# Moving three groups' last binarised FFN to the last scanned group, with early expert up products in their place

**Profiler page.** How to read it: one execution, slowest core, us unless ns; L and a number is a source line. 1 busy time by engine, 2 the same in 40 slices (tenths; PEclk the granted TensorE clock), 3 DMA queues, 4 the chain that set the end, 5 groups by cost and what they waited for, 6 DMA issues and landing times.

```text
span 1800.0 us, 35087 instructions
## 1 busy us (share of the span) xinstructions
PE 1567.8 (87%) x13496; PEld 1253.5 (70%) x13496; DVE 982.7 (55%) x2976; ACT 824.6 (46%) x2353; POOL 194.3 (11%) x319
## 2 busy tenths in 40 slices
PE   4898899686996986987788989999999999999886
PEld 3676667445855856657666668888888889988555
DVE  4679676378788787687663324444444442223102
ACT  2453454274664755655243324445444544344221
POOL 2222121100100101001210110111010100000000
PEclk8999999897997987988799759999999997899557
DMA  7000000000000000000000000000000000000000
GB/s 194 1 1 1 1 1 1 1 1 2 2 1 2 2 2 2 2 2 2 1 1 1 1 0 1 2 6 1 7 1 7 1 7 1 7 1 7 1 7 6
DMA packets 12071, 13.02 MB, mean 7 GB/s; under 512 B 1712, under 2 KB 10704, under 8 KB 11344
## 3 DMA queue, kind: packets, MB, share of 16 engines
q1 hardware_dynamic: 11904, 10.77, 2.3%
HBM read 8.67 MB, written 2.10 MB: 6 GB/s over the span
## 4 chain that ended last, share of the span: by engine, by line
issue 45%; POOL 3%; POOLq 2%; PE 1%; DVE 0%; DVEq 0%
POOL att_big L747 1%; POOL r_root_p L957 0%; POOL r_root_r L957 0%; POOL r_root_a L957 0%; POOLq L956 0%; POOL r_root_z L957 0%; POOLq L738 0%; POOLq L730 0%; PE r_up L1095 0%; PE r_down L1147 0%; POOL r_roots L949 0%; POOLq L734 0%; POOLq L948 0%; POOLq L736 0%; POOLq L732 0%
## 5 line engine op out<-in xcount | busy, mean ns | idle before, releaser
L1297 ACT ACTIVATE r_state<-r_scan 32x4 f32<-32x4 f32 x1024 | 170.5, 167 | 451.3 <-PE r_scan L1003 435.0
L1003 PEld LDWEIGHTS r_scan<-r_state,r_wideA 128*128 128x128 f32 x1522 | 248.5, 196 | 69.8 <-ACT r_state L1297 14.9
L1003 PE MATMUL r_scan<-r_state,r_wideA 128*128 128x4 f32 x1522 | 240.0, 228 | 7.9 <-ACT r_state L1297 7.8
L1496 DVE SCALAR_TENSOR_TENSOR x_all<-r_down,r_weight,x_all 128x128 f32<-128x128 f32 x256 | 72.1, 344 | 249.4 <-PE r_down L1120 249.4
L1120 PE MATMUL r_down<-moe,r_hT 128*128 128x128 f32 x1024 | 196.0, 311 | 0.0
L1095 PE MATMUL r_up<-r_x2T,moe 128*128 128x256 f32 x512 | 159.6, 420 | 5.3 <-ACT r_hT L1369 5.3
L2250 DVE TENSOR_TENSOR att_big<-at_ring,att_big 128x512 f16<-128x512 f32 x192 | 124.1, 685 | 46.2 <-ACT att_big L1902 45.5
L1120 PEld LDWEIGHTS r_down<-moe,r_hT 128*128 128x128 f32 x1024 | 147.4, 201 | 2.2
L331 PEld LDWEIGHTS f_down<-moe,f_hT 128*128 128x128 f32 x1024 | 126.3, 195 | 31.3 <-issue 25.4
L1902 ACT ACTIVATE att_big<-at_ring 128x512 f16<-128x512 f32 x192 | 111.4, 596 | 65.7 <-PE at_ring L2053 63.5
L331 PE MATMUL f_down<-moe,f_hT 128*128 128x128 f32 x1024 | 127.8, 279 | 3.5 <-ACT f_hT L218 3.5
(11 more groups left out here) (340 smaller groups left out, 3135.5 us busy)
## 6 DMA issues: line engine op xcount, KB each, us to landing
x_all<-in_x SPq DMA_DIRECT2D x8, 256.0 KB, 8.0
moe<-in_moe SPq DMA_DIRECT2D x2, 1024.0 KB, 11.2
out<-x_all SPq DMA_DIRECT2D x8, 256.0 KB, 2.3
att_big<-in_att_wq SPq DMA_DIRECT2D x1, 512.0 KB, 7.5
att_big<-in_att_wk SPq DMA_DIRECT2D x1, 512.0 KB, 9.5
att_big<-in_att_wv SPq DMA_DIRECT2D x1, 512.0 KB, 11.4
att_big<-in_att_wo SPq DMA_DIRECT2D x1, 512.0 KB, 11.5
bin<-in_bin SPq DMA_DIRECT2D x2, 256.0 KB, 3.8
```

Of the source, the lines that this page charges most:

```text
L1003: nc.tensor.matmul(at(to, t), weights[:, :], last, start=False, stop=(t == 127), skip_group_check=True).then_inc(s_step, 1)
L1297: nc.scalar.activation(at(state[b][0:STATE, :]), at(scan[b][0:STATE, :]), ACT.Tanh).then_inc(s_tanh, 1)
```

**Starting point.**

| | before |
|---|---|
| time, median of 3 | 1801.11 us (1800.96 to 1801.61) |
| profiled execution | 1801.87 us, span 1800.0 us |
| PE busy | 1567.8 us (87%) |
| PEld, DVE, ACT busy | 1253.5, 982.7, 824.6 us |
| scan steps on PE (L1003, wide) | 240.0 us busy, 1522 records, mean 228 ns |
| tanh on ACT (L1297) | 170.5 us busy, 451.3 us idle before, mostly for L1003 |

**Task.**

```python
x = x + 0.5 * _L0_ffn_ref(layernorm(x))      # small attention over the 4 entries, then 8 experts of 256
x = x + 0.5 * _L1_ffn_ref(layernorm(x))      # "a": binarised FFN, 128 -> 512 -> 128, Gelu
x = x + _L1_attn_ref(layernorm(x))           # "p", the scan over 1024 positions, then "r"
x = x + 0.5 * _L1_ffn_ref(layernorm(x))      # "z": the same binarised FFN once more

# _L1_attn_ref
def step(state, inp):
    xb_t, xd_t = inp
    state = tanh(state @ A.T + xb_t)         # 32 wide, one step after the other
    return state, state @ C.T + xd_t
y = layernorm(outs + x, ln_w, ln_b)
y = y + gelu(y @ W1.T + b1) @ W2.T + b2      # "r": 128 -> 512 -> 128
```

**Patch.** The FFN "z" of group h ran in body h+1 for every h. Now `Z_AT` places it: groups 0, 1 and 7 as before, group 2 in body 6, groups 3, 4, 5 and 6 in body 7, and none in bodies 3, 4 and 5. At the end of bodies 3, 4 and 5 come the first four up products of the experts of groups 5, 6 and 7 (`SOON`), which then drop out of the dense beginning of bodies 4, 5 and 6. Body 7 gets an order of its own on TensorE and VectorE, in which the FFNs overlap and the four z use two sets of hidden tiles and two banks in turn; quotas are set anew.

```diff
+        Z_AT = {1: (0,), 2: (1,), 3: (), 4: (), 5: (), 6: (2,), 7: (3, 4, 5, 6), 8: (7,)}
+        LATE = 7
+        SOON = (1, 5, 6, 7)
+        FREE = {3: 3, 4: 4, 6: 5}
+        odd = lambda k, g: k == "z" and g in FREE
+        hidden = lambda k, g: h_pre if k == "a" or odd(k, g) else h_post
+        misc = lambda k, g: down[0] if k == "a" or odd(k, g) else down[1]
...
                 def experts(g, h):
                     dense[0] = True
-                    if g != 1:
+                    if g not in SOON:
                         e_up(g, 0)
...
-                    if g != 1:
+                    if g not in SOON:
                         e_up(g, 1)
                     dense[0] = False
...
                 def second(G, h):
...
-                    if post:
-                        p_up("z", h)
-                        p_down("z", h, (0, 1))
+                    for of in later:
+                        p_up("z", of)
+                        p_down("z", of, (0, 1))
+                    if post and not later:
+                        e_up(G + 1, 0)
+                        e_up(G + 1, 1)
...
+                def last_scanned(h, later):          # TensorE, body 7
+                    p_turn("z", later[0])
+                    p_mix(h)
+                    p_up("z", later[0])
+                    p_turn("z", later[1])
+                    p_turn("r", h)
+                    p_down("z", later[0], range(FC))
+                    p_up("r", h)
+                    p_up("z", later[1])
+                    p_down("r", h, range(FC))
+                    p_turn("z", later[2])
+                    p_down("z", later[1], range(FC))
+                    p_up("z", later[2])
+                    p_turn("z", later[3])
+                    p_down("z", later[2], range(FC))
+                    p_up("z", later[3])
+                    p_down("z", later[3], range(FC))
...
+                def last_scanned(h, later):          # VectorE, body 7
+                    def normed(of):
+                        n_stats("z", of, grp(of))
+                        n_norm("z", of, grp(of))
+
+                    normed(later[0])
+                    n_T("z", later[0])
+                    v_mix(h)
+                    normed(later[1])
...
-QUOTA = {-1: 0.0, 0: 325.0, 1: 455.0, 2: 455.0, 3: 455.0, 4: 455.0, 5: 435.0, 6: 405.0, 7: 115.0, 8: 0.0}
+QUOTA = {-1: 0.0, 0: 325.0, 1: 455.0, 2: 455.0, 3: 415.0, 4: 415.0, 5: 390.0, 6: 405.0, 7: 295.0, 8: 0.0}
```

More of the change, by code:

```diff
@@ L874, in ffn_and_recurrence @@
         h_post = [sb(f"h_post{c}", [128, 512]) for c in range(FC)]
-        H = {"a": h_pre, "r": h_post, "z": h_post}
+        hidden = lambda k, g: h_pre if k == "a" or odd(k, g) else h_post
         scan = [bank(f"scan{i}") for i in range(2)]
@@ L880, in ffn_and_recurrence @@
         turn, front = S["turn"], S["front"]
-        MISC = {"a": down[0], "p": down[0], "r": down[1], "z": down[1]}
-        TURN = {"a": down[0], "p": down[0], "r": turn, "z": down[1]}
+        Z_AT = {1: (0,), 2: (1,), 3: (), 4: (), 5: (), 6: (2,), 7: (3, 4, 5, 6), 8: (7,)}
+        LATE = 7
+        SOON = (1, 5, 6, 7)
+        z_before = lambda g: sum(len(Z_AT[i]) for i in range(1, g))
+        r_before = lambda h: next(i for i in Z_AT if h in Z_AT[i])
+        FREE = {3: 3, 4: 4, 6: 5}
+        odd = lambda k, g: k == "z" and g in FREE
+        misc = lambda k, g: down[0] if k == "a" or odd(k, g) else down[1]
+        turn_of = lambda k, g: {"a": down[0], "p": down[0], "r": turn, "z": down[1] if g < 2 else front}[k]
         W1 = {"a": S["bin1"], "r": S["mlp1"], "z": S["bin1"]}
@@ L910, in ffn_and_recurrence @@
         for g in range(-1, GROUPS + 1):
[L911 to L916, removed]
+            e, r, a = ("e", g + 2), ("r", g - 1), ("a", g + 1)
+            order = [("e", g + 1, range(EARLY if g + 1 in SOON else 0, CHUNKS))]
+            if g == -1:
+                order += [e + ((0, 1),), a + (range(FC),), e + ((2, 3),)]
+            elif g == LATE:
+                order += [(k, of, range(FC)) for k, of in (("z", 3), r, ("z", 4), ("z", 5), ("z", 6))]
+            else:
+                order += [r + (range(FC),), a + (range(FC),)]
+                order += [("z", of, range(FC)) for of in Z_AT.get(g, ())]
+                if g + 2 in SOON:
+                    order += [e + (range(EARLY),)]
+            for k, of, chunks in order:
                 if 0 <= of < GROUPS:
-                    for c in range(FC):
+                    for c in chunks:
                         USE[k, of, c] = len(USE)
-                if k == "a" and g == -1:
-                    USE["e", 1, 2], USE["e", 1, 3] = len(USE), len(USE) + 1
         issued, needed = {}, {}
@@ L970, in _ @@
                     G, h = g + 1, g - 1
+                    late = Z_AT.get(g, ())
+                    if g == LATE:
+                        rsqrt("z", late[0])
+                        late = late[1:]
                     if h >= 0:
@@ L978, in _ @@
                         rsqrt("a", G)
-                    if h >= 0:
-                        rsqrt("z", h)
+                    for of in late:
+                        rsqrt("z", of)
                     if G + 3 < GROUPS:
@@ L1112, in e_down @@
                     if e == 1 and g >= 2:
-                        pe.wait_ge(s_x["z"], ONE + g - 2)
+                        pe.wait_ge(s_x["r"], ONE + g - 2)
+                        pe.wait_ge(s_x["z"], ONE + z_before(g - 1))
                     for s in range(NB):
@@ L1129, in p_turn @@
                     pe.wait_ge(s_xn[k], ONE + g + 1)
-                    turn_tiles(xn[k][g % 2], s_turn[k], TURN[k], ("turn", k, g))
+                    turn_tiles(xn[k][g % 2], s_turn[k], turn_of(k, g), ("turn", k, g))
                 def p_up(k, g, chunks=range(FC)):
@@ L1142, in p_down @@
                             pe.wait_ge(s_add, ONE + EXPERTS * min(g + 3, GROUPS))
+                            pe.wait_ge(s_x["z"], ONE + z_before(g + 1) - (g == GROUPS - 1))
+                        if k == "z" and c == 0:
+                            if odd(k, g):
+                                pe.wait_ge(s_x["z"], ONE + FREE[g])
+                            else:
+                                pe.wait_ge(s_x["r"], ONE + r_before(g))
                         for s in range(NB):
@@ L1146, in p_down @@
                                 pe.wait_ge(s_h, ONE + 2 * u + s // 2 + 1)
-                            ins = nc.tensor.matmul(MISC[k][:, s * 128:(s + 1) * 128],
-                                                   H[k][c][:, s * 128:(s + 1) * 128],
+                            ins = nc.tensor.matmul(misc(k, g)[:, s * 128:(s + 1) * 128],
+                                                   hidden(k, g)[c][:, s * 128:(s + 1) * 128],
                                                    W2[k][:, c * 128:(c + 1) * 128], start=(c == 0 and s == 0),
@@ L1214, in second @@
                 def second(G, h):
-                    pre, post = G < GROUPS, h >= 0
+                    pre, post, later = G < GROUPS, h >= 0, Z_AT.get(G - 1, ())
                     if post:
@@ L1221, in second @@
                         p_up("r", h, (2, 3))
-                        p_down("r", h, (0, 1, 2))
+                        p_down("r", h, (0, 1, 2) if later else (0, 1))
                     else:
@@ L1229, in second @@
                     if post:
-                        p_down("r", h, (3,))
+                        p_down("r", h, (3,) if later else (2,))
                     else:
@@ L1237, in second @@
                         pause(10)
-                    if post:
-                        p_turn("z", h)
+                    for of in later:
+                        p_turn("z", of)
                     if pre:
@@ L1243, in second @@
                         pause(3)
-                    if post:
-                        p_up("z", h)
-                        p_down("z", h, (0, 1))
-                    else:
+                    for of in later:
+                        p_up("z", of)
[3 more added lines that the diff above has]
+                        e_up(G + 1, 1)
+                    if not post:
                         pause(14)
@@ L1252, in second @@
                         p_turn("p", G)
-                    if post:
-                        p_down("z", h, (2, 3))
-                    else:
+                    for of in later:
+                        p_down("z", of, (2, 3))
+                    if post and not later:
+                        p_down("r", h, (3,))
+                    if not post:
                         pause(3)
@@ L1273, in _ @@
                         experts(G, h)
-                    elif h >= 0:
+                    elif h >= 0 and g != LATE:
                         p_mix(h)
@@ L1278, in _ @@
                         pause(3)
-                    second(G, h)
+                    if g == LATE:
+                        last_scanned(h, Z_AT[LATE])
+                    else:
+                        second(G, h)
```

(78 more changed lines are left out.)

**Estimate beforehand.** TensorE was taken to set the pace where work leaves, and its clock to decide body 7. From 1801 us, 23 saved in bodies 3 to 5 and 4 in body 7, plus 4 for the norm's wait: 1778 us, range 1757 to 1808.

**After the run.** New time over old: 1.0433, so slower.

| | before | after |
|---|---|---|
| time, median of 8 | 1801.34 us | 1879.44 us (1878.21 to 1881.41) |
| ratio, 95% interval | | 1.0433, 1.0422 to 1.0445 |
| span of the profiled execution | 1800.0 us | 1879.6 us |
| mean granted clock | 0.886 | 0.848 |
| PE busy | 1567.8 us (87%) | 1661.3 us (88%) |

What follows compares the result with a forecast made beforehand.

Steps and rivals of the forecast that it cites:

- 22.6 us saved by the three FFNs "z" that leave bodies 3 to 5, at 69 records in 10 us.: Bodies 3 to 5: removing three z of 52 TensorE records each, 7.5 us apiece at full clock, saves 22.6 us.
- The shorter quotas still leave room for a step and its tanh, as body 6, at 405, lasts only about 90 us.: Bodies 3 to 5: shorter quotas still fit a step and its tanh; body 6 took about 90 us between stores.
- The clock decides: Body 7, 532 TensorE records: 77 us at full clock, above the chain's 68 us, or 133 us at half clock.
- To come back after some 40 us of full work, as the dip around 1511 did.: Body 7: half clock for 160 records in 40 us, then 372 in 54 us; 94 us in all against 98.
- The strongest way to the other side, 1813 us,: Body 7 stays at clock 0.50 throughout, taking 133 us, 35 more: 1801 - 23 + 35 = 1813 us; slower had chance 0.17.

**Why the prediction failed.**

A body is the scan of one of the eight groups together with the products placed around it, and its quota is the nominal work between two of the scan's steps, small products of 4 columns. The forecast was 1778 us, 1757 to 1808, with 0.17 on slower; measured were 1879.4 us. The main cause: TensorE ran at half clock for about 297 us of bodies 3 to 7 in place of 141, with the same products and with hardly any idle time of its own (139.4 of 144 us busy in body 7). In bodies 3 to 5 the shorter quotas brought the clock down; in body 7 it fell as before and, with the step's 32-column weights, did not come back. 33 us of the loss came from bodies 3 to 6, 45 from body 7.

**22.6 us saved by the three FFNs "z" that leave bodies 3 to 5, at 69 records in 10 us.** This step took a clock of 1.00 for granted and failed. Bodies 3 to 6 grew by 33.0 us. The size was about right where the clock held: with the old quotas put back bodies 3 and 4 took 91.3 and 92.2 us against 96.8 and 98.4 before, 5.5 and 6.2 us less, where the forecast had 7.5 for each; with a quota of 455 in bodies 3 to 7, bodies 3 to 6 took 362.6 us against 396.6, and of these 34 us the end of the half-clock stretch that body 5 had before is a part. With the old quotas, body 5, at 435 without its z, was at half clock for some 61 us against 41 before and took 114.6 us against 109.5. So taking a product out was not free of an effect on the clock either.

**"The shorter quotas still leave room for a step and its tanh, as body 6, at 405, lasts only about 90 us."** This is the step that cost bodies 3 to 5. It looked at the quota as a question of room for the chain and not as one of the clock. The three shorter quotas alone, in the kernel before, made bodies 3 to 5 33.3 us and body 6 26.8 us longer than in the trace of before, and the kernel 4.1% slower; quotas of 455 in the changed kernel brought bodies 3, 4 and 5 from 104.3, 113.7 and 119.6 to 91.2, 92.2 and 88.4 us. Whether the number of steps or their place among the products does it was not taken apart. That body 6 held its clock at 405 before was no proof of a margin: in the run with the new quotas alone, body 6 fell too, with its own quota unchanged (118.7 us), and why was not tested.

The hint stood in the trace of before: bodies 1 to 4, at 455, had clocks of 0.97 to 1.00, body 5, at 435, had 40 us at half clock, which began at 1504, right behind router products of 1502.45 to 1503.49, and body 0, at 325, had a clock of 0.52 from 1010 to 1068. The prediction used the dip of body 5 for the pace and for the length of a recovery, and did not ask what had started it. The Trainium skill, in "TensorE: Matmul & The Clock Gate", Part 1, says that a monitor sets the clock by how busy the array has recently been, and in Part 4 that a transpose does not count as busy in the same way. No run here takes the transposes out. In body 3 of the changed kernel four of them stand 5 to 6.5 us ahead of the fall, with products of 128 columns and the router behind them, and bodies 1 and 2 pass the same products without a fall. Five other falls, in body 4 of the changed kernel, in bodies 4, 5 and 6 with the new quotas alone and in body 5 with the old quotas put back, come 1 to 2.5 us behind a wait of 0.90 us for a tanh. They agree with Part 1, though bodies 1 and 2 have the same wait and no fall. The fall in body 3, with no idle time in the 6 us before it, shows that a busy share of 100% in the records is no sign of safety.

**"The clock decides" in body 7, 77 us at full clock against 133 at half.** Right as a mechanism, and 11 us too low in size: at half clock from its fifth microsecond to its end, the body took 144.4 us. TensorE was idle for 4.6 us of them, 3.2 of these in the wait for the first norm, and while busy it did 38.7 records in 10 us and not 40.

**"To come back after some 40 us of full work, as the dip around 1511 did."** This was the forecast for the clock in body 7, and it failed. The dip of body 5 had steps with the weights padded to 128 columns; body 7, below a quota of 360, sends 32-column ones. With 32-column weights the clock never came back in a trace of body 7, at quotas of 115, 295 or 455 (99.0, 144.4 and 145.8 us). Body 0, at 325 the one other body with 32-column steps, also stayed at half clock from 1013 us to its end at 1068, and came back near 1074, in the up products without steps that open body 1. With padded weights the clock came back in all three traces: after some 30 us at 455 (body 7 of 100.9 us), after some 40 us at 295 (105.0 us), and, with 455 in bodies 3 to 7, where 11 more bare steps open body 7, only after about 100 us (133.6 us). It was not so in every run: with the padded weights at 295 two of four runs took 1872 and 1873 us in place of 1840 and 1842, at the mean clock of the unaltered change, and have no trace. The prediction carried a recovery over from a stretch whose steps were of another form. What in the padded weights counts, their load or the wider product, was not taken apart.

**The strongest way to the other side, 1813 us,** had the state of body 7 right, at 133 us, but kept the 23 us of gain in the other bodies. With the 11 us that body 7 took beyond 133, and 56 us between 23 saved and 33 lost in bodies 3 to 6, it comes to 1880 us. Both halves of the loss hang on the same clock, and were priced as if only one could fail.

**What to carry to other kernels.**

In this kernel, which interleaves tiny dependent products with large ones, the spacing of the tiny ones was also a setting for TensorE's clock. In a kernel of this kind, before taking work out or setting them closer, look for half-clock stretches in the bodies that already have the smallest spacing, and see what precedes their start. A forecast in records per 10 us needs the clock of each body as a separate term, and its losses may all come together. A dip that ended by itself says nothing on another stretch unless the instructions there have the same shapes.

**What the runs showed of the hardware.**

- The granted clock fell to 0.50 and stayed there for some 24 to 140 us, also where the records show TensorE busy for 20.00 of 20.00 us (body 7 with 32-column weights at a quota of 455, 1740 to 1780 us). A full busy share in the profile did not bring the clock back.
- Weights of a 4-column product, padded from 32 to 128 columns with zeros, changed whether the clock came back: at a quota of 455 body 7 took 100.9 us with them on one chip, and 145.8 us without on another; at 295, on one chip, 105.0 us in the traced run with them and 144.5 us without. The padded load takes longer on the engine (a median of 190 against 128 ns in one trace), and the bodies were still 44.9 and 39.5 us shorter.
- The time to the return varies. Body 7 with padded weights at 455 was at half clock for 31 us and for 102 us in two traces, with the same large products and 11 more bare steps at its start in the second, and with padded weights at 295 four runs of one kernel fell into two pairs some 32 us apart.
- The kernel before took 1784 to 1789 us in seven of nine runs on one chip (1820 and 1822 us in the other two), and 1800 to 1803 us on another, with mean clocks of 0.893 to 0.898 (0.873 and 0.874) and of 0.886: more than many a change brings.
